# The bias of q, k and v as a two-row TensorE product in a kernel of two transformer-like layers

## Chip, cores and metric

One NeuronCore of a Trainium2 chip runs the whole program in one launch. The metric is the time of one execution on the device in microseconds; a run of several executions gives a median. Times inside an execution are microseconds from the start of its span in the profile.

## What is computed

Four blocks with residuals over x of 2048 tokens by 256: attention, a mixture of experts, a state-space block, and an MLP. The change lies in the first. Its attention is over the eight heads of a group within a token, not over tokens:

```python
x = x + _L0_attn_ref(_layernorm(x, axis=-1), Wq, bq, Wkv, bkv)

def _L0_attn_ref(x, Wq, bq, Wkv, bkv):
    q = (x @ Wq + bq).reshape(B, L, GROUPS, HPG, HEAD_DIM)
    kv = (x @ Wkv + bkv).reshape(B, L, GROUPS, 2, HEAD_DIM)
    k, v = (kv[:, :, :, 0], kv[:, :, :, 1])
    scores = jnp.einsum('blghd,blgd->blgh', q, k)[..., None] / math.sqrt(HEAD_DIM)
    ...
    return (attn * v[:, :, :, None, :]).reshape(B, L, EMBED_DIM)
```

q has 256 columns, k and v together 64, in 4 groups of 8 heads of 8, so a token's row of q, k and v is 320 wide.

## The kernel before

The 2048 tokens are 16 tiles of 128, four tiles to a chunk, so there are four chunks (c = 0 to 3). Every engine has its own program, written out by hand, and runs it in order; semaphores join the programs.

float32 products are made from two float32r halves: `mm3` (lines 387 to 391) adds high·high, high·low and low·high. For a tile of q, k and v that is six products, `xTh`/`xTl` (128 rows by 128 tokens) against `wqh`/`wql` (128 rows by 320 columns), into one PSUM bank; `qkv(c)` (line 1675) makes four tiles.

The way of a chunk through attention:

- SyncE loads X by chunks (lines 1040 and 1044), the constants `K` (1041), the weights of q, k and v (1042, through `stage`), then the bias, spread over 128 partitions (1045, 1046), all on one queue.
- VectorE: mean and variance (`moments_of_x`), the normed rows (`norm_scale`); TensorE transposes them (`pe_norm`, line 1666), ScalarE copies the high half `xTh` (line 1178), VectorE writes the low half `xTl` (`dve_rest`, line 1387).
- TensorE: `qkv(c)`. ScalarE copies each tile from PSUM into `qc` and `kvc` (`qkv_rows`, lines 1192 and 1193).
- VectorE, `scores(c)`: adds the bias to `kvc` and `qc` (1402, 1403), multiplies q by k into `prod` (1406), sums over the head (1408), finds the largest (1410) and subtracts it (1412).
- ScalarE: `exp(c)` (line 1185). VectorE, `attend(c)`: sum, reciprocal, weight (1418 to 1423).
- GpSimd, `attended(c)`: weight times v into `prod` (1107), then adds it to X (1110). Its program also writes the low halves of some weights (`split_low`, line 381: `wql`, `gtl`, `sgul`, `sdl`).
- VectorE: the moments of X after attention (`moments_after`), for the next block.

The orders that are written out, around the change:

- VectorE: moments 0, moments 1, normed rows 0, moments 2, normed rows 1, `xTl` 0, moments 3, normed rows 2, `xTl` 1, normed rows 3, scores 0, `xTl` 2, scores 1, `xTl` 3, attend 0, scores 2, attend 1, scores 3, moments after 0, attend 2, moments after 1, ...
- ScalarE: square roots 0 and 1, `xTh` 0, weights, root 2, `xTh` 1, root 3, copies 0, `xTh` 2, copies 1, `xTh` 3, a small weight, copies 2, exp 0, a weight (`sguh`), copies 3, exp 1, exp 2, exp 3, ...
- TensorE: transposes 0 and 1, products 0, transposes 2, products 1, transposes 3, products 2, products 3.
- GpSimd: `wql`, `gtl`, attended 0, `sgul`, attended 1, attended 2, `sdl`, attended 3.

The copies of chunk c go to `qc[c % 2]`, so they wait for the product of chunk c - 2. Line 1674 and after are TensorE's program, with `qkv(c)` called from line 1704.

Of the kernel before, what the change touches and what calls it, by code (L numbers as in the profile page):

```python
# [5 lines left out]
ALU = mybir.AluOpType  # L6
ACT = mybir.ActivationFunctionType
AX_X = mybir.AxisListType.X
F32 = mybir.dt.float32
F32R = mybir.dt.float32r  # L10
# [3 lines left out]
P = 128  # L14
# [3 lines left out]
TOKENS, DM = 2048, 256  # L18
# [3 lines left out]
TPC = CH // P  # L22
KT = DM // P
# [3 lines left out]
KV = 2 * HD * GROUPS  # L27

E, F, TOPK = 8, 176, 2
# [16 lines left out]
def build_program(nc, x, consts, wq, bq, wkv, bkv, gate_t, w_gu_t, w_down_t, sw_gu_t, sw_down_t, w_in, conv_w,  # L46
# [4 lines left out]
    with ExitStack() as ctx:  # L51
        def sem(name):
            return ctx.enter_context(nc.semaphore(name))

        def sb(name, shape, dt=F32, where=ctx):
            return where.enter_context(nc.sbuf_tensor(name, shape, dt))
# [9 lines left out]
        ones = sb("ones", [P, P])  # L66
# [13 lines left out]
        def region(allocate, size):  # L80

            with ExitStack() as r:
                base = nc.sbuf_base
                got = allocate(r)
                assert nc.sbuf_base - base <= size, (allocate.__name__, nc.sbuf_base - base, size)
            return got
# [37 lines left out]

        def attention_region(r):
            return (sb("wqh", [P, KT, DM + KV], F32R, r), sb("wql", [P, KT, DM + KV], F32R, r),
                    sb("bias_qkv", [P, DM + KV], F32, r), attention_rows(r, 0))

        def attention_rows(r, i):

            return (sb(f"qc{i}", [P, TPC, DM], F32, r), [sb(f"kvc{2 * i + j}", [P, TPC, KV], F32, r) for j in range(2)],
                    sb(f"att{i}", [P, 6, TPC * HEADS], F32, r))
# [2 lines left out]
            return [sb(f"prod{c}", [P, TPC, DM], F32, r) for c in range(NC)]  # L135

        def attention_rest(r):
            return attention_rows(r, 1)

        def shared_region(r):  # L140
            return ([sb(f"s_act{i}", [P, CH], F32, r) for i in range(3)],
# [15 lines left out]
        d1h = sb("d1h", [P, E, DM], F32R, moe)  # L157
        d1l = sb("d1l", [P, E, DM], F32R, moe)

        rows1 = region(attention_rest, 2 * E * DM * 4)  # L160
        qc, kvc, att = zip(rows0, rows1)
        kvc = kvc[0] + kvc[1]
        d2h = sb("d2h", [P, E, DM], F32R, moe)
# [92 lines left out]
        s_rstd, s_xhat, s_xT = sem("rstd"), sem("xhat_ready"), sem("xT_in_psum")  # L256
        s_xTh, s_xTl = sem("xT_high"), sem("xT_low")
        s_qkv, s_qkvb, s_prod, s_score = sem("qkv_in_psum"), sem("qkv_copied"), sem("qk_products"), sem("scores")
        s_biased = sem("qkv_biased")
        s_shift, s_exp, s_att, s_value, s_x1 = (sem("scores_shifted"), sem("scores_exp"), sem("attention_step"), sem("weighted_value"),  # L260
                                                   sem("x_after_attention"))
        s_lT, s_lcopy, s_logit, s_lshift, s_lexp, s_route = sem("logits_by_expert"), sem("logits_copied"), sem("logits"), sem("logits_shifted"), sem("logits_exp"), sem("route_step")
# [78 lines left out]
        def wait_split(eng, n):  # L341

            if n == W_OUT:
                eng.wait_ge(s_wolo, 1)
            elif LOADS_A <= n < LOADS_B:
                eng.wait_ge(s_elo, n - LOADS_A + 1)
            else:
                eng.wait_ge(s_wlo, n + (n < W_OUT) - (LOADS_B - LOADS_A) * (n >= LOADS_B))

        def stage_weights(eng, n):  # L350
            if n >= 2:
                wait_split(eng, n - 2)
            for _, _, dram, part in loads[n]:
                eng.dma_start(part, dram).then_inc(s_wld[n % 2], 16)
# [29 lines left out]
        def bc(ap, shape):  # L384
            return ap.broadcast_to(shape)

        def mm3(o, ah, al, bh, bl, first, last):

            nc.tensor.matmul(o, ah, bh, start=first, stop=False)  # L389
            nc.tensor.matmul(o, ah, bl, start=False, stop=False)  # L390
            return nc.tensor.matmul(o, al, bh, start=False, stop=last)  # L391
# [646 lines left out]
        @block.sync  # L1038
        def _(sp):
            sp.dma_start(X[:, 0:TPC, :], x_t[:, 0:TPC, :]).then_inc(s_xld[0], 16)  # L1040
            sp.dma_start(K[:], consts.rearrange("p (i n) -> p i n", i=5)).then_inc(s_const, 16)
            stage_weights(sp, 0)
            for c in range(1, NC):
                sp.dma_start(X[:, c * TPC:(c + 1) * TPC, :], x_t[:, c * TPC:(c + 1) * TPC, :]).then_inc(s_xld[c], 16)
            sp.dma_start(bias_qkv[:, 0:DM], bc(bq.rearrange("(o n) -> o n", o=1), [P, DM])).then_inc(s_bias, 16)
            sp.dma_start(bias_qkv[:, DM:], bc(bkv.rearrange("(o n) -> o n", o=1), [P, KV])).then_inc(s_bias, 16)
            stage_weights(sp, 1)
            for n in range(2, LOADS_A + 2):
                stage_weights(sp, n)
            xn_t = xn_dram.rearrange("(t p) d -> p t d", p=P)  # L1050
            for c in range(NC):
                sp.wait_ge(s_xhat, TPC * (NC + c + 1))
                sp.dma_start(xn_t[:, c * TPC:(c + 1) * TPC, :], xhat[:, c * TPC:(c + 1) * TPC, :]).then_inc(s_xst, 16)
            for n in range(LOADS_A + 2, LOADS_B):
                stage_weights(sp, n)

            sp.dma_start(nw[:], norm_w).then_inc(s_cload, 16)
            sp.dma_start(cw[:], conv_w.rearrange("p (m k) -> p m k", k=CONV)).then_inc(s_cload, 16)
            sp.dma_start(cb[:], conv_b).then_inc(s_cload, 16)
            for i, v in enumerate((a_neg, d_skip, dt_bias)):  # L1060
                sp.dma_start(head_row[:, i, :], bc(v.rearrange("(o n) -> o n", o=1), [P, NH])).then_inc(s_cload, 16)
            sp.wait_ge(s_dn, SLOT_TILES)
            for n in range(LOADS_B, LOADS_C):
                stage_weights(sp, n)
            if upto < 4:
                return

            sp.wait_ge(s_xtr, NT)
            for n in range(LOADS_C, LOADS_C + 2):
                stage_weights(sp, n)  # L1070
            sp.wait_ge(s_cur, 3 * NT)
            sp.dma_start(wv[0][:], w2_t.rearrange("(j p) d -> p j d", p=P)).then_inc(s_w2ld, 16)
            for n in range(LOADS_C + 2, LOADS_D):
                stage_weights(sp, n)
            for c in range(NC):
                sp.wait_ge(s_out, (c + 1) * TPC)
                sp.dma_start(out_t[:, c * TPC:(c + 1) * TPC, :], X[:, c * TPC:(c + 1) * TPC, :]).then_inc(s_stored, 16)
            sp.wait_ge(s_stored, 16 * NC)
# [91 lines left out]
        def norm_sqrt(act, n):  # L1170
            part = slice(n % NC * TPC, (n % NC + 1) * TPC)
            act.wait_ge(s_var, n + 1)
            nc.scalar.activation(std[:, part], var[:, part], ACT.Sqrt).then_inc(s_std, 1)
# [7 lines left out]
        def _(act):  # L1181
# [5 lines left out]
            def qkv_rows(c):  # L1187
                need(act, s_prod, c - 1)
                for i in range(TPC):
# [2 lines left out]
                    a(qc[c % 2][:, i, :], qkv_bank(t)[:, 0:DM], ACT.Copy)  # L1192
                    a(kvc[c][:, i, :], qkv_bank(t)[:, DM:DM + KV], ACT.Copy).then_inc(s_qkvb, 1)

            norm_sqrt(act, 0)
            norm_sqrt(act, 1)
            norm_high(act, 0)
# [193 lines left out]
        def _(dve):  # L1391
            v = nc.vector
            one = lambda ap: ap.rearrange("p (n o) -> p n o", o=1)

            def scores(c):

                (score, top, shift, _, _, _), (key, _) = attention_of(c)
                dve.wait_ge(s_qkvb, TPC * (c + 1))
                if c == 0:
                    dve.wait_ge(s_bias, 32)  # L1400
                q_rows, kv_rows = qc[c % 2][:], kvc[c][:]
                v.tensor_tensor(kv_rows, kv_rows, bc(bias_qkv[:, DM:].rearrange("p (o n) -> p o n", o=1), [P, TPC, KV]), ALU.add)
                v.tensor_tensor(q_rows, q_rows, bc(bias_qkv[:, 0:DM].rearrange("p (o n) -> p o n", o=1), [P, TPC, DM]),
                                ALU.add).then_inc(s_biased, 1)
                dve.wait_ge(s_biased, c + 1)
                v.tensor_tensor(heads_of(prod[c][:]), heads_of(qc[c % 2][:]), key, ALU.mult).then_inc(s_prod, 1)
                dve.wait_ge(s_prod, c + 1)
                v.tensor_reduce(score, prod[c][:].rearrange("p t (n d) -> p (t n) d", d=HD), AX_X, ALU.add).then_inc(s_score, 1)
                dve.wait_ge(s_score, 2 * c + 1)
                v.tensor_reduce(top, one(score), AX_X, ALU.max).then_inc(s_score, 1)  # L1410
                dve.wait_ge(s_score, 2 * c + 2)
                v.tensor_tensor(shift, score, top, ALU.subtract).then_inc(s_shift, 1)
# [12 lines left out]
            def moments_of_x(c):  # L1425
                dve.wait_ge(s_xld[c], 16)
                norm_moments(dve, c)
# [4 lines left out]


            moments_of_x(0)
            moments_of_x(1)
            norm_scale(dve, 0)
            moments_of_x(2)
# [233 lines left out]
        def _(pe):  # L1671
# [2 lines left out]

            def qkv(c):
                wait_split(pe, 0)
                pe.wait_ge(s_xTl, KT * (c + 1))
                for i in range(TPC):
                    t, cols = c * TPC + i, slice(i * P, (i + 1) * P)
                    need(pe, s_qkvb, t - 3)  # L1680
                    rows = qkv_bank(t)[:, 0:DM + KV]
                    for k in range(KT):
                        last = mm3(rows, xTh[:, c, k, cols], xTl[:, c, k, cols], wqh[:, k, :], wql[:, k, :], k == 0, k == KT - 1)
                    last.then_inc(s_qkv, 1)

            def router(c):
# [207 lines left out]
```

## Time and profile before

| | us |
|---|---|
| median of 3 runs | 708.95 (704.07 to 712.29) |
| the profiled execution | 710.79 |
| its span | 708.6 |
| TensorE busy | 566.8 (80%) |
| VectorE busy | 474.0 (67%) |
| ScalarE busy | 291.9 (41%) |
| GpSimd busy | 229.6 (32%) |

The shares are means over stages that have different limits: attention lies in the first 60 us or so, routing follows, the experts run from about 130 to 280, the state-space block to about 560 and the MLP to the end. What a change in attention is worth is read in attention. The timelines used below list instructions in order of time: start, duration, engine, line, operation, output, input, shape, and in square brackets the idle time ahead of it and what ended it.

### The profile page before, as it was taken

The page shows a single profiled execution, that of the slowest core. Times are in us where ns is not written, and L with a number is a line of the kernel's source. Part 1 is how long each engine was busy: PE and PEld are TensorE (multiplying, and loading weights), DVE is VectorE, ACT ScalarE, POOL GpSimd, SP SyncE. Part 2 cuts the span into 40 slices and gives each one's busy share as a digit, 9 for nine tenths or more (in the row PEclk, how much of TensorE's full clock was granted, in tenths as well). Part 3 has the DMA queues.
Part 4 walks back from the last instruction along what each step waited for, and adds up shares of the span by engine and source line. Part 5 has one row for each costly group of instructions (what it writes and reads, how often), then busy time and mean ns, then how long its engine had stood idle before and what let it go on. Part 6 is the DMA issues. An engine that isn't in the chain of part 4 may idle for free. (4 is left out here: it accounts for less than half of the span.)

```text
span 708.6 us, 9756 instructions
## 1 busy us (share of the span) xinstructions
PE 566.8 (80%) x3095; PEld 452.1 (64%) x3096; DVE 474.0 (67%) x934; ACT 291.9 (41%) x634; POOL 229.6 (32%) x182
## 2 busy tenths in 40 slices
PE   2721757799999995979878589999971597999997
PEld 1710436688888784757756356777650476889897
DVE  5999987444444247788874599999969854535341
ACT  2523442254454323777676334444441242423220
POOL 1075103043332043533000698788729300000000
PEclk9975786899999897799999899999995799999999
DMA  5211323033333322211000100000100000000001
GB/s 165 62 41 42 132 98 83 1 105 96 96 102 97 124 64 67 59 31 53 0 1 1 59 0 1 1 0 0 59 30 30 1 0 1 1 31 0 31 1 60
DMA packets 22640, 32.39 MB, mean 46 GB/s; under 512 B 3856, under 2 KB 18672, under 8 KB 22608
## 3 DMA queue, kind: packets, MB, share of 16 engines
q1 hardware_dynamic: 13584, 17.55, 7.7%
q0 software_dynamic: 3408, 9.31, 4.8%
q10 hardware_dynamic: 5616, 5.11, 2.1%
q8 instruction: 19, 0.31, 0.2%
q14 instruction: 13, 0.11, 0.1%
HBM read 22.66 MB, written 9.31 MB: 45 GB/s over the span
## 5 line engine op out<-in xcount | busy, mean ns | idle before, releaser
L1127 POOL DMA_INDIRECT gx<-normed_rows,row_i x39 | 38.4, 985 | 115.0 <-PE bank L1780 76.0
L1666 PE MATMUL bank<-K,xhat 128*128 128x128 f32 x128 | 25.8, 340 | 61.6 <-DVE xhat L1365 61.6
L389 PE MATMUL bank<-xTh,w1h 128*128 128x512 f32 x128 | 53.0, 414 | 16.7 <-DVE xTl L1387 15.6
L1666 PEld LDWEIGHTS bank<-K,xhat 128*128 128x128 f32 x128 | 18.3, 166 | 68.5 <-issue 59.0
L992 DVE TENSOR_TENSOR h_act<-h_act,bank 128x512 f32<-128x512 f32 x32 | 21.9, 687 | 54.1 <-ACT h_act L952 54.1
L1135 POOL DMA_INDIRECT xs<-slots_out,slot_i x32 | 35.6, 1112 | 65.2 <-DVE X L722 35.3
L696 POOL TENSOR_TENSOR R<-K,dts 128x1024 f32<-128x1024 f32 x16 | 31.2, 1948 | 69.2 <-DVE dts L817 69.2
L952 ACT ACTIVATE h_act<-bank 128x512 f32<-128x512 f32 x32 | 19.0, 598 | 78.4 <-PE bank L391 78.4
L391 PE MATMUL bank<-xTh,w1l 128*128 128x512 f32 x128 | 51.1, 399 | 0.0
L390 PE MATMUL bank<-xTl,w1h 128*128 128x512 f32 x128 | 50.9, 398 | 0.0
L745 DVE SCALAR_TENSOR_TENSOR cv<-xin,cw,cv 128x512 f32<-128x512 f32 x48 | 35.6, 744 | 16.7 <-ACT cv L570 16.7
L389 PEld LDWEIGHTS bank<-xTh,w1h 128*128 128x128 f32 x128 | 24.8, 194 | 23.5 <-issue 12.9
L516 PEld LDWEIGHTS bank<-xdt,Mt 128*128 128x128 f32 x256 | 30.7, 192 | 10.4 <-issue 8.2
L1611 DVE TENSOR_TENSOR gxl<-bank,gxh 128x256 fp32r<-128x256 f32 x39 | 16.5, 424 | 30.0 <-ACT gxh L1274 30.0
L390 PE MATMUL bank<-w2l,hh 128*128 128x256 f32 x128 | 36.2, 283 | 0.0
L391 PE MATMUL bank<-w2h,hl 128*128 128x256 f32 x128 | 36.2, 283 | 0.0
L389 PE MATMUL bank<-w2h,hh 128*128 128x256 f32 x128 | 36.2, 283 | 0.0
L508 PE MATMUL bank<-R,K 128*128 128x512 f32 x64 | 32.0, 625 | 0.9 <-POOL R L696 0.9
L516 PE MATMUL bank<-xdt,Mt 128*128 128x64 f32 x256 | 30.5, 272 | 2.5 <-DVE ya L870 2.5
L389 PE MATMUL bank<-guh,gxh 128*128 x78 | 28.6, 367 | 3.7 <-issue 2.9
L1365 DVE TENSOR_SCALAR xhat<-X,mv,rstd 128x256 f32<-128x256 f32 x64 | 31.1, 532 | 0.5
L1617 DVE TENSOR_TENSOR eg<-e_act,bank 128x176 f32<-128x176 f32 x39 | 13.2, 338 | 26.6 <-ACT e_act L1279 26.6
(281 smaller groups left out, 1860.7 us busy)
## 6 DMA issues: line engine op xcount, KB each, us to landing
slots_out<-yo ACTq DMA_DIRECT2D x39, 128.0 KB, 1.7
stage<-in_w_gu_t SPq DMA_DIRECT2D x4, 704.0 KB, 4.6
X<-in_x SPq DMA_DIRECT2D x4, 512.0 KB, 6.7
normed_rows<-xhat SPq DMA_DIRECT2D x4, 512.0 KB, 2.9
stage<-in_w_t SPq DMA_DIRECT2D x4, 512.0 KB, 3.5
out<-X SPq DMA_DIRECT2D x4, 512.0 KB, 2.9
stage<-in_w_in SPq DMA_DIRECT2D x2, 644.0 KB, 5.0
stage<-in_w_down_t SPq DMA_DIRECT2D x2, 512.0 KB, 4.1
```

The source lines that it names most:

```text
L389: nc.tensor.matmul(o, ah, bh, start=first, stop=False)
L390: nc.tensor.matmul(o, ah, bl, start=False, stop=False)
L391: return nc.tensor.matmul(o, al, bh, start=False, stop=last)
L508: last = nc.tensor.matmul(banks[1 + i][:], after, R[b][:, half_, :].rearrange("p h l -> p (h l)"), start=True, stop=True)
L516: last = nc.tensor.matmul(banks[3][:, h * HP:(h + 1) * HP], Mt[b][:, h, :], xdt[b][:, h, :], start=True, stop=True)
L696: g.tensor_tensor(R[b][:], bc(tri.rearrange("p (o l) -> p o l", o=1), full), bc(dts[:, 2, one, :].rearrange("p o h -> p h o"), full), ALU. ...
L745: v.scalar_tensor_tensor(cv[n % 3][:], xin[n % 3][:, k:k + CH], cw[:, m, k:k + 1], cv[n % 3][:], ALU.mult, ALU.add).then_inc(s_conv, 1)
L992: v.tensor_tensor(h_act[n % 3][:], h_act[n % 3][:], banks[2 + n % 2][:], ALU.mult).then_inc(s_hm, 1)
L1127: g.indirect_dma_start(gx[j % 4][:], None, xn_dram, bass.IndirectOffsetOnAxis(row_i[:, j:j + 1], 0)).then_inc(s_gx[j % 4], 16)
L1135: g.indirect_dma_start(got[t % 4][:, k, :], None, ys_dram, bass.IndirectOffsetOnAxis(slot_i[:, k, t:t + 1], 0)).then_inc(s_got[t % 4], 16)
L1365: nc.vector.tensor_scalar(xhat[:, t, :], X[:, t, :], mv[:, t, 0:1], rstd[:, t:t + 1], ALU.subtract, ALU.mult).then_inc(s_xhat, 1)
L1666: last = nc.tensor.transpose(norm_bank(n, k)[:, i * P:(i + 1) * P], xhat[:, c * TPC + i, k * P:(k + 1) * P], ident)
```

## The change

The bias is no longer added by VectorE to the copied rows. It is the first product of each tile's accumulation: two rows of ones (128 columns) against two rows of 320 columns, of which lane 0 holds the high half of the bias and lane 1 the low half. So a tile has seven products in place of six, and VectorE's two additions of each chunk are gone.

The two rows are made once: the bias is loaded onto two partitions, ahead of the first weights on SyncE's queue; ScalarE writes its high half (as its first instruction); VectorE, between the moments of chunk 0 and of chunk 1, makes the ones, a sign per lane (+1 and -1 from the identity), the bias on lane 1 alone, and from these the lane row. TensorE waits for it before its products.

```diff
-                    sb("bias_qkv", [P, DM + KV], F32, r), attention_rows(r, 0))
+                    sb("bias_qkv", [2, 2, DM + KV], F32, r), attention_rows(r, 0))
...
-            return attention_rows(r, 1)
+            return attention_rows(r, 1), sb("bias_r", [2, 2, DM + KV], F32R, r), sb("ones_r", [2, P], F32R, r), sb("sign", [2, 1], F32, r)
...
             sp.dma_start(K[:], consts.rearrange("p (i n) -> p i n", i=5)).then_inc(s_const, 16)
+            sp.dma_start(bias_qkv[:, 0, 0:DM], bc(bq.rearrange("(o n) -> o n", o=1), [2, DM])).then_inc(s_bias, 16)
+            sp.dma_start(bias_qkv[:, 0, DM:], bc(bkv.rearrange("(o n) -> o n", o=1), [2, KV])).then_inc(s_bias, 16)
             stage_weights(sp, 0)
             for c in range(1, NC):
                 sp.dma_start(X[:, c * TPC:(c + 1) * TPC, :], x_t[:, c * TPC:(c + 1) * TPC, :]).then_inc(s_xld[c], 16)
-            sp.dma_start(bias_qkv[:, 0:DM], bc(bq.rearrange("(o n) -> o n", o=1), [P, DM])).then_inc(s_bias, 16)
-            sp.dma_start(bias_qkv[:, DM:], bc(bkv.rearrange("(o n) -> o n", o=1), [P, KV])).then_inc(s_bias, 16)
...
+            act.wait_ge(s_bias, 32)
+            a(bias_r[:, 0, :], bias_qkv[:, 0, :], ACT.Copy).then_inc(s_bhigh, 1)
             norm_sqrt(act, 0)
...
                 dve.wait_ge(s_qkvb, TPC * (c + 1))
-                if c == 0:
-                    dve.wait_ge(s_bias, 32)
-                q_rows, kv_rows = qc[c % 2][:], kvc[c][:]
-                v.tensor_tensor(kv_rows, kv_rows, bc(bias_qkv[:, DM:].rearrange("p (o n) -> p o n", o=1), [P, TPC, KV]), ALU.add)
-                v.tensor_tensor(q_rows, q_rows, bc(bias_qkv[:, 0:DM].rearrange("p (o n) -> p o n", o=1), [P, TPC, DM]),
-                                ALU.add).then_inc(s_biased, 1)
-                dve.wait_ge(s_biased, c + 1)
                 v.tensor_tensor(heads_of(prod[c][:]), heads_of(qc[c % 2][:]), key, ALU.mult).then_inc(s_prod, 1)
...
             moments_of_x(0)
+            dve.wait_ge(s_const, 16)
+            dve.wait_ge(s_set, 1)
+            dve.wait_ge(s_bhigh, 1)
+            v.tensor_copy(ones_r[:], ones[0:2, :])
+            v.tensor_tensor(sign[:], ident[0:2, 0:1], ident[0:2, 1:2], ALU.subtract).then_inc(s_bsplit, 1)
+            v.tensor_scalar(bias_qkv[:, 1, :], bias_qkv[:, 0, :], ident[0:2, 1:2], None, ALU.mult).then_inc(s_bsplit, 1)
+            dve.wait_ge(s_bsplit, 2)
+            v.scalar_tensor_tensor(bias_r[:, 1, :], bias_r[:, 0, :].bitcast(F32), sign[:], bias_qkv[:, 1, :], ALU.mult, ALU.add).then_inc(s_bsplit, 1)
             moments_of_x(1)
...
                 wait_split(pe, 0)
+                pe.wait_ge(s_bsplit, 3)
                 pe.wait_ge(s_xTl, KT * (c + 1))
...
                     rows = qkv_bank(t)[:, 0:DM + KV]
+                    mm(rows, ones_r[:], bias_r[:, 1, :], start=True, stop=False)
                     for k in range(KT):
-                        last = mm3(rows, xTh[:, c, k, cols], xTl[:, c, k, cols], wqh[:, k, :], wql[:, k, :], k == 0, k == KT - 1)
+                        last = mm3(rows, xTh[:, c, k, cols], xTl[:, c, k, cols], wqh[:, k, :], wql[:, k, :], False, k == KT - 1)
```

## Rows read from the trace of the kernel before

**Rows 1.** Stretch: length, busy us of PE, PEld, DVE, ACT, POOL; clock, DMA.

```profile
9.00:90.00 81.00, 40.31 (x211) 30.03 (x212) 78.28 (x165) 31.01 (x75) 27.17 (x14) 0.79 0.24 74
```

**Rows 2.** Timeline of VectorE, first half: start us, us, instruction, idle before it.

```profile
8.95 1.41 DVE L1342 BATCH_NORM_STATS2 stats<-X 128x6 f32<-128x256 f32 x4 [2.67 <-DMA X<-in_x]
...
23.75 0.42 DVE L1402 TENSOR_TENSOR kvc<-kvc,bias_qkv 128x256 f32<-128x256 f32 x1
...
25.34 1.22 DVE L1406 TENSOR_TENSOR prod<-qc,kvc 128x1024 f32<-128x1024 f32 x1
...
28.38 1.28 DVE L1387 TENSOR_TENSOR xTl<-bank,xTh 128x512 fp32r<-128x512 f32 x2
...
35.71 0.29 DVE L1418 TENSOR_REDUCE att<-att 128x128 f32<-128x128 f32 x1 [0.23 <-ACT att L1185]
```

**Rows 3.** Timeline of ScalarE around the first exponential.

```profile
23.10 0.22 ACT L1193 ACTIVATE kvc<-bank 128x64 f32<-128x64 f32 x1
...
33.84 0.22 ACT L1193 ACTIVATE kvc<-bank 128x64 f32<-128x64 f32 x1
34.08 1.28 ACT L1185 ACT_TABLE_LOAD   x1
35.37 0.31 ACT L1185 ACTIVATE att<-att 128x128 f32<-128x128 f32 x1
```

**Rows 4.** Timeline of VectorE, second half.

```profile
37.23 0.42 DVE L1402 TENSOR_TENSOR kvc<-kvc,bias_qkv 128x256 f32<-128x256 f32 x1
37.57 2.98 DVE L1403 TENSOR_TENSOR qc<-qc,bias_qkv 128x1024 f32<-128x1024 f32 x1
40.59 3.24 DVE L1406 TENSOR_TENSOR prod<-qc,kvc 128x1024 f32<-128x1024 f32 x1
...
45.44 1.55 DVE L1412 TENSOR_TENSOR att<-att 128x128 f32<-128x128 f32 x1
...
58.61 0.28 DVE L1418 TENSOR_REDUCE att<-att 128x128 f32<-128x128 f32 x1
...
59.91 0.29 DVE L1423 TENSOR_TENSOR att<-att 128x128 f32<-128x128 f32 x1
```

**Rows 5.** Timeline of GpSimd, second half.

```profile
37.39 2.07 POOL L1107 TENSOR_TENSOR prod<-att,kvc 128x1024 f32<-128x1024 f32 x1 [8.19 <-DVE att L1423]
39.54 3.20 POOL L1110 TENSOR_TENSOR X<-X,prod 128x1024 f32<-128x1024 f32 x1
42.71 4.13 POOL L381 TENSOR_TENSOR sgul<-stage,sguh 128x1408 fp32r<-128x1408 f32 x1
```

**Rows 6.** DMA issues of the first 12 us: count, KB, us to landing.

```profile
stage<-in_wkv SPq DMA_DIRECT2D x1, 64.0 KB, 5.2
```

**Rows 7.** Timeline of TensorE in attention.

```profile
22.62 1.03 PE L1666 MATMUL bank<-K,xhat 128*128 128x128 f32 x8
23.41 0.39 PE L389 MATMUL bank<-wqh,xTh 128*128 128x320 f32 x1
...
27.01 1.04 PE L1666 MATMUL bank<-K,xhat 128*128 128x128 f32 x8
29.77 0.39 PE L389 MATMUL bank<-wqh,xTh 128*128 128x320 f32 x1 [1.72 <-POOL gtl L381]
```

**Rows 8.** Timeline of TensorE in the expert stage (48*128: a tile of 48 rows).

```profile
200.02 0.28 PE L391 MATMUL bank<-d1h,egl 128*128 x1
200.23 0.39 PE L389 MATMUL bank<-d2h,egh 48*128 x1
200.45 0.28 PE L390 MATMUL bank<-d2l,egh 48*128 x1
200.57 0.28 PE L391 MATMUL bank<-d2h,egl 48*128 x1
200.78 0.44 PE L1780 MATMUL bank<-K,gx 128*128 128x128 f32 x2
```

**Rows 9.** Granted clock in tenths, 40 slices of 17.7 us (the page, part 2).

```profile
PEclk9975786899999897799999899999995799999999
```

More of the change, by code:

```diff
@@ L158, in build_program @@
         d1l = sb("d1l", [P, E, DM], F32R, moe)
-        rows1 = region(attention_rest, 2 * E * DM * 4)
+        rows1, bias_r, ones_r, sign = region(attention_rest, 2 * E * DM * 4)
         qc, kvc, att = zip(rows0, rows1)
@@ L258, in build_program @@
         s_qkv, s_qkvb, s_prod, s_score = sem("qkv_in_psum"), sem("qkv_copied"), sem("qk_products"), sem("scores")
-        s_biased = sem("qkv_biased")
+        s_bhigh, s_bsplit = sem("bias_high"), sem("bias_split")
         s_shift, s_exp, s_att, s_value, s_x1 = (sem("scores_shifted"), sem("scores_exp"), sem("attention_step"), sem("weighted_value"),
```

## The prediction

> **What bounds the kernel now.** I read three views. First the busy time by stretch: from 9 us, when the second chunk of X has landed, to 90 us VectorE is busy for 78.28 of 81 us [rows 1]. So the attention stage runs at VectorE's pace, and an instruction taken from it there is worth its whole duration, as long as no other engine is then last. Second the timelines of VectorE, GpSimd, ScalarE and TensorE between 23 and 60 us, since the four bias additions and all that could be last in their place lie there. Third a stretch of TensorE in the expert stage, since a product of few rows between products of 128 rows doesn't occur in attention before the change, but does there. I number the chunks 0 to 3.
>
> The stage has two halves. In the first (chunks 0 and 1) GpSimd is nearly idle and VectorE goes from one instruction to the next. It is let go at 35.71 by the exponential of ScalarE [rows 2]. That exponential stands in ScalarE's program behind the copies of chunk **2**: the last one ends at 34.06 (33.84 + 0.22), then come a table load and the exponential, to 35.68 [rows 3]. So VectorE is only 0.2 us late for TensorE and ScalarE there: what it saves before 35.7 it can't keep, unless the copies of chunk 2 come sooner too.
>
> In the second half (37 to 60 us) VectorE and GpSimd take turns. The addition to q of chunk 2 begins at 37.57 and takes 2.98 us [rows 4], where the same size alone takes 1.22 (the product of chunk 0, 25.34 [rows 2]). GpSimd's product of chunk 0 ran from 37.39 to 39.46 [rows 5], and the addition ended 1.09 us after that. The next pair repeats it: GpSimd's X add ends at 42.74, VectorE's product, issued at 40.59, ends at 43.83, again 1.09 later. And GpSimd's X add ended 2.19 us after VectorE's addition, sgul (issued at 42.71) 3.01 us after VectorE's product [rows 4, 5]. So a VectorE operation with two SBUF inputs and a GpSimd operation exclude each other for whole instructions, and the one that waits is served next.
>
> **What the change removes.** Eight additions of VectorE. In chunk 0 the pair takes 25.34 - 23.75 = 1.59 us, in chunk 1 the same; in chunk 2 it takes 40.59 - 37.23 = 3.36 us, in chunk 3 about the same [rows 2, 4].
>
> **What it adds ahead.** Two bias loads of two rows are issued before the first weights, so the second chunk of X is issued about 1 us later. VectorE waits for that chunk for 2.67 us, up to 8.95 [rows 2]. The queue is full at that time: the 64 KB of Wkv, issued just ahead, land 5.2 us after their issue [rows 6], so a later issue mostly means less standing in the queue. I take 0.1 us, with 0 and 1 as ends. The four small VectorE operations lie in that gap of 2.67 us: 256 elements take 0.42 us [rows 2], 320 by proportion 0.53, four of them at most 2.1. They begin when ScalarE has copied the bias; should it be late, up to 1 us shows, which the same upper end covers. ScalarE's wait for the bias delays a square root whose result VectorE uses only after the gap.
>
> **What it adds on TensorE.** Sixteen products of two rows, 320 columns. A tile of six products goes on at (27.01 - 23.41) / 24 = 0.15 us a product [rows 7]. If the new one fitted in like the others, it would cost 0.15. But its two rows interrupt products of 128 rows. In the expert stage the 48-row products do so: from start to start the steady step is 0.12 us (200.45 to 200.57), but the last 128-row product before the switch takes 0.21 and the first 48-row product 0.22, so 0.09 + 0.10 is lost; on the way back it is 0.21 again (200.57 to 200.78), 0.09 lost, and another 0.10 by symmetry for the first 128-row product [rows 8]. A switch there and back costs 0.38 us, and a tile has one of each: 0.15 + 0.38 = 0.53 us, 2.1 us for a chunk of four tiles. The ends are 0.15 (nothing lost) and 1.1 (all of it doubled, for TensorE at its lower clock). I take 0.53, as the rows with few partitions are the nearest.
>
> The Trainium skill says the same in "TensorEngine Tiling (Array Packing)", Key Properties: a change of tiling mode, not just of tile, drains the TensorE. The other way speaks the Trainium skill in "TensorE: Matmul & The Clock Gate", section "Architectural detail: the array is 16× 32×32, not 1× 128×128": the queue pulls weight loads ahead of running matmuls. By the first the sum is the one below, by the second that of the first rival; the 48-row steps agree with the first.
>
> **First half, summed.** Copies of chunk 0 end at 23.32 (23.10 + 0.22 [rows 3]) + 2.1 = 25.4; VectorE, ready at 23.75, waits 1.7 us, more than the 1.59 it saved. Its product to the xTl of chunk 2 takes 28.38 - 25.34 = 3.04 us [rows 2], so that xTl is written from 28.5 to 29.8. On TensorE the transposes of chunk 3 move from 27.01 to 27.01 + 4.2 = 31.2, and the products of chunk 2 begin 0.79 us later (as 23.41 follows 22.62) at 32.0, no longer held by VectorE; before, they began at 29.77, where TensorE could have begun at 27.01 + 0.79 = 27.80, 2.0 us sooner [rows 7]. From there to the last copy it took 34.06 - 29.77 = 4.29 us, now 6.4: 38.4. With the 1.65 us to the end of the exponential (34.06 to 35.71) VectorE's attend of chunk 0 begins at 40.05, **4.3 us later than before**: 6.3 us of TensorE work less the 2.0 of slack.
>
> **Second half, summed** on the old clock, then moved by 4.3. The product of chunk 2 takes the addition's place at 37.23, ahead of GpSimd's product (37.39), and ends at 38.45. GpSimd's product follows, about 1.9 us: 40.35. VectorE's subtraction waits for it and ends 0.15 later (46.99 against 46.84 for sgul in [rows 4, 5]): 40.5. X add, 2.19: 42.7. VectorE's weight of chunk 1: 42.85. sgul, 3.01: 45.9. Product of chunk 3, 1.09: 46.95. GpSimd's product: 48.85. Subtraction: 49.0. X add: 51.2. VectorE's moments of the first chunk after attention have begun at 48.9; their last step waits for X add, and the sum, reciprocal and weight of chunk 2 follow: from 58.61 to 59.91 it was 1.30 us [rows 4], so the weight starts at 52.45. It was 59.91: **7.5 us earlier**. If VectorE went ahead of sgul with its product, it would be about 1 us more. The copies of chunk 3 end near 44.1, the exponential of chunk 1 near 44.4, and VectorE wants it at 44.8: just in time.
>
> Sum: 7.5 - 4.3 - 0.1 = 3.1 us earlier. After that the order is the old one, paced by VectorE, so the shift is kept. The profiled execution took 710.79 us (span 708.6): 707.7 for it. It is 1.84 above the median of 708.95, from which I predict 705.9. What a measurement can tell from no change is about 1%, 7.1 us.
>
> **Rivals.**
> 1. The switch is hidden and the product costs 0.15 us a tile. Then a chunk adds 0.6, three add 1.8 against 2.0 of slack, the first half ends 0.2 sooner, and 7.5 + 0.2 - 0.1 = 7.6 us are saved: 701.3, faster by 1.1%. For it: 128-row loads are hidden at 0.15 a step [rows 7]. Against it: the 48-row steps [rows 8]. Chance 0.15. The Trainium skill's "TensorE: Matmul & The Clock Gate", in the section named above, would have it so.
> 2. Slower: TensorE, broken up by the switches, stays at its lower clock (1.2 GHz) through chunks 0 to 2. Each step is then 320 columns / 1.2 GHz = 0.27 instead of 0.15 and a tile's addition about 1.1: a chunk takes 24 × 0.12 + 4.2 = 7.1 us longer, three 21 less 2.0 of slack, less 7.5: 11.5 us lost, 720. It decides from the point where three chunks take 9.5 us more, 0.8 a tile; to 1% slower it needs 1.4 a tile. For it: the granted clock falls to 0.5 in the fourth slice, in which TensorE stands for long [rows 9]. Against it: the expert stage has two such switches in every step and shows mostly 9 [rows 9]. Chance 0.10.
> 3. No gain: the second chunk of X or the small operations come 1 us late and a tile costs 0.65 to 0.8: 7.5 - (7.8 to 9.6 - 2.0) - 1 is 0.7 saved to 1.1 lost, 708.2 to 710. Chance 0.15.
>
> **The numbers.** The forecast, a tile's price of 0.4 to 0.65, gives 4.6 to 1.6 us saved, 704.3 to 707.3; chance 0.60. The range takes in rival 1 below and rival 3 with a little of the scatter above: 700.5 to 711. Faster by over 1% is rival 1, 0.15; slower by over 1% is rival 2 and some scatter, 0.12; within 1% 0.73.
>
> **What would show it.** Steps around the two-row products of 0.2 us and more, and tiles of about 1.4 us instead of 0.88 (right), or 1.03 (rival 1). VectorE idle ahead of the product of chunk 0 and 1 for copies, and ahead of L1418 of chunk 0, for 3 to 4 us (rival 1: none there). L1406 of chunk 2 at 1.22 us, and L1412 waiting for GpSimd. The second weights of attention about 3 us earlier on the clock. Steps of 0.27 beyond 22 us would show rival 2; moments of chunk 1 later than 9.1 us would show rival 3. The sum is wrong if GpSimd gets the pair before L1406 of chunk 2.

## The result, and the profile after

The changed kernel takes 712.9 us (median of 4 runs, 712.7 to 716.83) where the kernel before takes 706.51 beside it (4 runs, 703.4 to 712.29): ratio 1.0086, 95% interval 1.0047 to 1.0125. It is slower by 0.9%, and the time lies 1.9 us above the upper end of the range. The profiled execution took 712.82 us, its span 710.9. The same kernel again, 12 runs on another chip, gave 711.68 (708.39 to 721.43) against 709.03: ratio 1.0059 (1.0027 to 1.0092). Ratios and intervals leave out executions more than 1.5% above the fastest of the same kernel: one of these 12, and one of the 10 of e4; for e10, where it would be five of six, no ratio is given.

The stretch of [rows 1], with the same columns, in the trace after:

```profile
9.00:90.00 81.00, 52.70 (x229) 36.35 (x230) 66.91 (x155) 31.09 (x75) 26.15 (x14) 0.83 0.24 74
```

VectorE went from 78.28 to 66.91 us busy, 11.4 less. TensorE went from 40.31 to 52.70, 12.4 more; 16 more products at the forecast 0.53 would be 8.5. So work did leave VectorE, and more came to TensorE than it should. The timeline of VectorE after shows where that ends up (columns as in [rows 2]; L1401 is L1406 of before, L1413 is L1418, L1418 is L1423):

```profile
7.79 1.40 DVE L1344 BATCH_NORM_STATS2 stats<-X 128x6 f32<-128x256 f32 x4 [0.68 <-DMA X<-in_x]
...
27.29 1.23 DVE L1401 TENSOR_TENSOR prod<-qc,kvc 128x1024 f32<-128x1024 f32 x1 [4.59 <-ACT kvc L1193]
...
34.95 1.23 DVE L1401 TENSOR_TENSOR prod<-qc,kvc 128x1024 f32<-128x1024 f32 x1 [3.33 <-ACT kvc L1193]
...
43.08 0.29 DVE L1413 TENSOR_REDUCE att<-att 128x128 f32<-128x128 f32 x1 [3.81 <-ACT att L1185]
...
44.60 1.22 DVE L1401 TENSOR_TENSOR prod<-qc,kvc 128x1024 f32<-128x1024 f32 x1
...
50.12 4.16 DVE L1401 TENSOR_TENSOR prod<-qc,kvc 128x1024 f32<-128x1024 f32 x1
...
59.75 0.29 DVE L1418 TENSOR_TENSOR att<-att 128x128 f32<-128x128 f32 x1
```

VectorE now stands three times for TensorE's tiles by way of ScalarE: 4.59, 3.33 and 3.81 us. The attend of chunk 0 begins at 43.08 instead of 35.71 [rows 2], 7.4 us later. From there to the weight of chunk 2 (the two marks used from here on: **attend 0** and **the weight**) it is 59.75 - 43.08 = 16.67 us instead of 59.91 - 35.71 = 24.20 [rows 2, 4], 7.5 less. The two cancel: the weight stands 0.16 us earlier than before. Behind it lie 651.1 us here and 648.7 in the profile of before; two more profiles of the same changed kernel (e5, e12) have 647.1 and 646.9 there, and one more with the old attention (e11) 647.2, so those 2.4 us are scatter and not the change's.

The 7.4 us come from TensorE. Its timeline after, chunk 0 and the start of chunk 1:

```profile
16.84 0.60 PE L1686 MATMUL bank<-bias_r,ones_r 2*128 2x320 f32 x1
...
19.27 0.63 PE L1686 MATMUL bank<-bias_r,ones_r 2*128 2x320 f32 x1
19.83 0.64 PE L389 MATMUL bank<-wqh,xTh 128*128 128x320 f32 x1
20.27 0.47 PE L390 MATMUL bank<-wql,xTh 128*128 128x320 f32 x1
20.53 0.47 PE L391 MATMUL bank<-wqh,xTl 128*128 128x320 f32 x1
...
21.73 0.63 PE L1686 MATMUL bank<-bias_r,ones_r 2*128 2x320 f32 x1
...
26.52 1.91 PE L1669 MATMUL bank<-K,xhat 128*128 128x128 f32 x8
28.36 0.63 PE L1686 MATMUL bank<-bias_r,ones_r 2*128 2x320 f32 x1
...
30.08 0.41 PE L1686 MATMUL bank<-bias_r,ones_r 2*128 2x320 f32 x1
30.41 0.42 PE L389 MATMUL bank<-wqh,xTh 128*128 128x320 f32 x1
30.67 0.31 PE L390 MATMUL bank<-wql,xTh 128*128 128x320 f32 x1
30.82 0.31 PE L391 MATMUL bank<-wqh,xTl 128*128 128x320 f32 x1
...
31.49 0.41 PE L1686 MATMUL bank<-bias_r,ones_r 2*128 2x320 f32 x1
```

In chunk 1 the steps between 128-row products are 0.15 us (30.67 to 30.82), the level of 2.4 GHz, and a tile takes 31.49 - 30.08 = 1.41. In chunk 0 they are 0.26 (20.27 to 20.53), the level of 1.2 GHz, and a tile takes 21.73 - 19.27 = 2.46. The eight transposes behind it take 1.91 instead of 1.03 [rows 7]. The trace's record of the granted clock rises at 29.12. In the kernel before it rose at 20.26, 2.3 us into chunk 0, and there the steps go from 0.27 to 0.15. Timeline of TensorE before:

```profile
17.99 0.61 PE L389 MATMUL bank<-wqh,xTh 128*128 128x320 f32 x1
...
19.73 0.47 PE L389 MATMUL bank<-wqh,xTh 128*128 128x320 f32 x1
20.00 0.43 PE L390 MATMUL bank<-wql,xTh 128*128 128x320 f32 x1
20.26 0.32 PE L391 MATMUL bank<-wqh,xTl 128*128 128x320 f32 x1
20.42 0.31 PE L389 MATMUL bank<-wqh,xTh 128*128 128x320 f32 x1
20.56 0.31 PE L390 MATMUL bank<-wql,xTh 128*128 128x320 f32 x1
```

The clock column of the stretch (0.79 in [rows 1], 0.83 here) doesn't show the late rise: what lies ahead of the record's first entry counts as 1.00 in it, so that 17 to 26.5 us reads 1.00 although the steps there are 0.27. Early in a kernel only the steps tell the level.

### The profile page after: what moved, and what is told of

It is laid out like the page before. It is cut to its first block and busy times, and to the rows that moved or that the text cites. A ratio compares the mean times of both kernels' runs of the same rounds, so it can differ in the third digit from the quotient of the medians.

```text
span 710.9 us, 9789 instructions
## 1 busy us (share of the span) xinstructions
PE 582.4 (82%) x3111; PEld 462.4 (65%) x3112; DVE 464.9 (65%) x930; ACT 293.8 (41%) x636; POOL 227.9 (32%) x182
```

## The experiments

**The theory**: a two-row product costs a tile 0.53 us wherever TensorE is at 2.4 GHz, and beside that the sixteen of them, coming every 1.4 to 2.5 us, put off the rise of the clock, so that chunk 0 and its transposes run at 1.2 GHz. **The rivals**: the seventh product as such is too much work; another part of the change (bias loads, small operations) is late; the low clock alone, without the change of tile shape, is the whole loss.

The first four kernels ran on one chip, with 708.9 us (16 runs) for the kernel before.

**e1: the same product with 128 rows.** The bias is loaded onto 128 partitions; all lanes but two are zeros.

```diff
-sb("bias_r", [2, 2, DM + KV], F32R, r), sb("ones_r", [2, P], F32R, r)
+sb("bias_r", [P, 2, DM + KV], F32R, r), sb("ones_r", [P, P], F32R, r)
-sp.dma_start(bias_qkv[:, 0, 0:DM], bc(..., [2, DM]))
+sp.dma_start(bias_qkv[:, 0, 0:DM], bc(..., [P, DM]))
```

> The bias product has 128 rows (lanes 2 to 127 are zero) in place of two, so nothing else changes but the number of rows; the bias is loaded onto 128 partitions. Theory (the two rows make TensorE change its mode, which costs 0.38 us a tile and keeps it at 1.2 GHz through chunk 0): no step above 0.2 us around the bias product once the clock is up, a tile of 1.03 us, the clock up about 3 us after the first product of chunk 0, VectorE's L1413 of chunk 0 at about 34.5 us instead of 43.1, and about 8 us less than before, ratio 0.989. Rival (a seventh product with its own start costs this much whatever its rows): L1413 stays near 43 and the ratio near 1.009.

703.78 us, ratio 0.9935 (0.9905 to 0.9965): faster than before, with the same number of products as the change. Timeline of TensorE of this kernel, end of chunk 0:

```profile
24.96 0.31 PE L1686 MATMUL bank<-bias_r,ones_r 128*128 128x320 f32 x1
25.11 0.31 PE L389 MATMUL bank<-wqh,xTh 128*128 128x320 f32 x1
...
25.98 1.04 PE L1669 MATMUL bank<-K,xhat 128*128 128x128 f32 x8
```

The seventh product costs its 0.15 us here, and the tile takes 1.02, transposes 1.04. Attend 0 comes at 38.31, not at the expected 34.5: the wide bias load holds X up (e7 has the same product without it). The timeline of VectorE has

```profile
10.91 1.41 DVE L1344 BATCH_NORM_STATS2 stats<-X 128x6 f32<-128x256 f32 x4 [0.68 <-DMA X<-in_x]
...
38.31 0.29 DVE L1413 TENSOR_REDUCE att<-att 128x128 f32<-128x128 f32 x1 [2.28 <-ACT att L1185]
```

the second chunk 3.1 us later than in the change (10.91 against 7.79), and attend 0 still 4.8 us sooner. So the seventh product isn't too much; its two rows are.

**e2: the product left out**, everything else of the change kept. The bias is then missing from q, k and v.

```diff
-mm(rows, ones_r[:], bias_r[:, 1, :], start=True, stop=False)
-last = mm3(..., False, k == KT - 1)
+last = mm3(..., k == 0, k == KT - 1)
```

> The change without the bias product: the bias is left out of q, k and v. Theory (TensorE's price is in attention, VectorE's saving of 7.5 us in the second half is real and is kept to the end): L1413 of chunk 0 at about 33 to 34 us, the second weights (L1418 of chunk 2) about 9 us earlier than before, ratio 0.986 to 0.988. Rival (the saving is lost after attention, in the experts or later): the second weights 9 us earlier, but the ratio 0.995 or more.

699.35 us, ratio 0.9862 (0.9819 to 0.9905). Timeline of VectorE:

```profile
33.09 0.29 DVE L1413 TENSOR_REDUCE att<-att 128x128 f32<-128x128 f32 x1 [1.81 <-ACT att L1185]
...
49.76 0.29 DVE L1418 TENSOR_TENSOR att<-att 128x128 f32<-128x128 f32 x1
```

The loads and the small operations, all still there, cost nothing that shows: attend 0 is 10.0 us sooner than in the change, from the product alone. The second half is again 49.76 - 33.09 = 16.67.

**e3: product and additions both.** VectorE adds a tile of zeros where it used to add the bias.

```diff
+v.tensor_tensor(kv_rows, kv_rows, bc(zero_b[:, DM:]...), ALU.add)
+v.tensor_tensor(q_rows, q_rows, bc(zero_b[:, 0:DM]...), ALU.add).then_inc(s_biased, 1)
```

> The two-row product of the change, and VectorE's additions put back with a tile of zeros: only what the change adds. Theory: L1413 of chunk 0 at about 43 us as in the change, the second half as long as before, so the second weights about 7 us later than before and the ratio near 1.011. Rival (the product's price is hidden and the loss comes from elsewhere): ratio below 1.004.

718.78 us, ratio 1.0155 (1.0075 to 1.0235). Timeline of VectorE:

```profile
42.87 0.29 DVE L1423 TENSOR_REDUCE att<-att 128x128 f32<-128x128 f32 x1 [2.21 <-ACT att L1188]
...
44.72 2.98 DVE L1408 TENSOR_TENSOR qc<-qc,zero_b 128x1024 f32<-128x1024 f32 x1
...
67.08 0.29 DVE L1428 TENSOR_TENSOR att<-att 128x128 f32<-128x128 f32 x1
```

The two halves come apart: attend 0 is as late as in the change (42.87), the second half as long as before (67.08 - 42.87 = 24.21). The product sets the first half, the additions the second, and neither mends the other.

**e4: the change, with TensorE kept busy ahead of chunk 0** by transposes of a constant into a bank that nobody reads.

```diff
+keep_busy(22)                               # 22 transposes
 pe_norm(pe, 0)
+keep_busy(5)
-pe_norm(pe, 1)
+pe_norm(pe, 1, lambda i: keep_busy(2))     # 2 after each of three tiles
```

> The change, with transposes of a constant into an unused bank ahead of chunk 0 (22 before the first transposes of X, 5 behind them, 2 after each of three of the next), so that TensorE stands less before its first products. Theory (3 us of the loss is that TensorE stays at 1.2 GHz through chunk 0): steps of 0.15 from the first tile on, chunk 0 in 5.6 us instead of 9.8, L1413 of chunk 0 at about 39 us, ratio 0.995 to before and 0.994 to the change. Rival (the low level comes from the two-row products alone): chunk 0 as slow as in the change, same time.

704.86 us, ratio 0.9929 (0.9905 to 0.9952). Timeline of TensorE:

```profile
5.09 4.71 PE L1710 MATMUL bank<-K 128*128 128x128 f32 x22 [5.09 <-DMA K<-in_consts]
...
16.85 0.38 PE L1688 MATMUL bank<-bias_r,ones_r 2*128 2x320 f32 x1 [0.52 <-DVE xTl L1389]
...
18.23 0.41 PE L1688 MATMUL bank<-bias_r,ones_r 2*128 2x320 f32 x1
...
19.64 0.41 PE L1688 MATMUL bank<-bias_r,ones_r 2*128 2x320 f32 x1
...
22.36 1.03 PE L1669 MATMUL bank<-K,xhat 128*128 128x128 f32 x8
```

The clock rises at 9.43, during the transposes, and stays up. Chunk 0 now has the forecast price: tiles of 1.41 (18.23 to 19.64), 5.5 us for the chunk where the change took 26.52 - 16.84 = 9.7. Attend 0 comes at 37.73 and the weight at 54.40. With the two-row products untouched, 5.4 of the 7.4 us are gone. So the low clock is most of what attend 0 loses against before. It is not all of what the products cost: without them (e2) attend 0 is at 33.09, 4.6 us sooner still.

The next four ran on another chip, 709.03 us (23 runs) for the kernel before. One of them, the change unaltered (e5), is the second measurement given at the top.

> The changed kernel once more. What is left open: the second weights (L1418 of chunk 2) came 0.16 us earlier than before, and yet its span was 2.3 us longer. Theory (behind the second weights nothing is slower; executions differ by 2 us either way in where TensorE's clock falls): the second weights near 59.7 us, the rest of the span between 646 and 651 us as in the other kernels, ratio 1.000 to 1.007. Rival (the change costs something behind attention): the rest 651 us again, ratio 1.006 to 1.010.

Its clock rises at 27.89, attend 0 comes at 42.55 and the weight at 59.23.

**e6: the four two-row products of a chunk together**, each into its own bank, ahead of the chunk's 24 others.

```diff
 for i in range(TPC):
-    t, cols = c * TPC + i, slice(i * P, (i + 1) * P)
+    t = c * TPC + i
     need(pe, s_qkvb, t - 3)
-    rows = qkv_bank(t)[:, 0:DM + KV]
-    mm(rows, ones_r[:], bias_r[:, 1, :], start=True, stop=False)
+    mm(qkv_bank(t)[:, 0:DM + KV], ones_r[:], bias_r[:, 1, :], start=True, stop=False)
+for i in range(TPC):
+    t, cols = c * TPC + i, slice(i * P, (i + 1) * P)
```

> The four two-row products of a chunk are issued together ahead of its 24 others, into their four banks: as many products as in the change, but one change of mode there and back a chunk in place of four. Theory (the change of mode costs, not the product of two rows): steps of about 0.15 us between the two-row products once the clock is up, 0.38 lost once a chunk, the clock up within about 4 us of the first product, L1413 of chunk 0 at 35 to 37 us, ratio 0.989 to 0.993. Rival (each product of two rows is slow by itself): steps of 0.33 or more between them, L1413 of chunk 0 above 41, ratio above 1.0.

704.53 us, ratio 0.9955 (0.9923 to 0.9987). Timeline of TensorE:

```profile
16.81 1.40 PE L1685 MATMUL bank<-bias_r,ones_r 2*128 2x320 f32 x4
...
24.50 0.84 PE L1685 MATMUL bank<-bias_r,ones_r 2*128 2x320 f32 x4
25.27 0.42 PE L389 MATMUL bank<-wqh,xTh 128*128 128x320 f32 x1
...
28.89 1.04 PE L1669 MATMUL bank<-K,xhat 128*128 128x128 f32 x8
```

The same products, in the same number, with one switch there and back a chunk instead of four: chunk 1 takes 28.89 - 24.50 = 4.39 us instead of 4 × 1.41 = 5.64. Three switches spared save 1.25, 0.42 each, where the prediction had 0.38. And the clock rises at 22.08, within chunk 0: what TensorE did ahead of the rise was a run of 128-row products, from 18.14 on, without a switch among them. It came 5.3 us after the chunk's first product, not within the expected 4, and the ratio is above the 0.993 expected. Attend 0 comes at 36.60, as expected.

**e7: 128 rows without the wide load.** As e1, but the bias is loaded onto two lanes as in the change, and GpSimd clears the other lanes early.

```diff
+g.memset(bias_r[:, 1, :].bitcast(F32), 0.0).then_inc(s_zero, 1)
-a(bias_r[:, 0, :], bias_qkv[:, 0, :], ACT.Copy)
+a(bias_r[0:2, 0, :], bias_qkv[:, 0, :], ACT.Copy)
+dve.wait_ge(s_zero, 1)
-v.scalar_tensor_tensor(bias_r[:, 1, :], ...)
+v.scalar_tensor_tensor(bias_r[0:2, 1, :], ...)
```

> 128 rows as in e1, but the bias is loaded onto two lanes as in the change and GpSimd clears the other lanes at the start, so that the second chunk of X isn't held up (10.9 us in e1, 7.8 in the change). Theory: moments of chunk 1 at 7.8 us, L1413 of chunk 0 at about 35 us, the second weights at about 52 us, ratio 0.989. Rival (what e1 lost ahead is hidden by TensorE): as e1, L1413 at 38, ratio 0.993.

700.32 us (695.83 to 701.52), ratio 0.9886 (0.984 to 0.9933). It beats both kernels. Timelines of TensorE, then of VectorE:

```profile
18.89 0.32 PE L1689 MATMUL bank<-bias_r,ones_r 128*128 128x320 f32 x1
...
19.92 0.31 PE L1689 MATMUL bank<-bias_r,ones_r 128*128 128x320 f32 x1
```

```profile
7.83 1.41 DVE L1346 BATCH_NORM_STATS2 stats<-X 128x6 f32<-128x256 f32 x4 [0.56 <-DMA X<-in_x]
...
34.28 0.29 DVE L1415 TENSOR_REDUCE att<-att 128x128 f32<-128x128 f32 x1 [2.28 <-ACT att L1187]
...
50.95 0.29 DVE L1420 TENSOR_TENSOR att<-att 128x128 f32<-128x128 f32 x1
```

A tile takes 1.03 us, the 0.88 of before and one step of 0.15, and the clock rises at 18.88 by itself. The weight comes 9.0 us sooner than before. The time is near the 701.3 of rival 1, which left the switch out; rival 1 had the weight 7.6 us sooner.

**e8: e7 with the transposes of e4.**

```diff
+keep_busy(22)
 pe_norm(pe, 0)
+keep_busy(5)
-pe_norm(pe, 1)
+pe_norm(pe, 1, lambda i: keep_busy(2))
```

> e7 with the transposes of e4 ahead of chunk 0. Theory: no switch and no step at the lower clock, L1413 of chunk 0 at about 33.6 us (33.1 without any bias product in e2), the second weights at 50.3 us, ratio 0.986. Rival (the clock doesn't matter once the switch is gone): as e7.

700.35 us, ratio 0.9876 (0.9822 to 0.993): no difference to e7. The clock is up from 10.61, and attend 0 comes at 34.12 where e7 has 34.28. Once the switch is gone, a rise at 10.61 instead of 18.88 is worth nothing that can be measured here.

**e9 and e10: before and after, cut behind the router logits**, to see attention alone: the program stores X there and ends, and the experts and all that follows are left out.

```diff
-out, upto=9):
+out, upto=1):
+if upto < 2:
+    sp.wait_ge(s_x1, NC)
+    sp.dma_start(out_t, X[:]).then_inc(s_stored, 16)
```

> The kernel before, cut behind the router's logits: X after attention is stored and the program ends, so the experts and all that follows are left out. Together with e10 it shows how much of the change's time lies up to there, over many executions. About 90 us of span in every execution.

> The changed kernel with the same cut. Theory A (the loss that the two profiled executions don't show in attention lies in attention in the other executions, as the rise of TensorE's clock falls differently): the median 2 to 4 us above e9, with a spread of some us. Theory B (attention is even with before, as in the profiled executions, and the loss comes behind it): within 0.7 us of e9, with a spread under 1 us.

Before: 92.29 us, five runs within 92.17 to 92.48. The change: 97.62, its six runs 92.17, 93.78, 97.59, 97.64, 103.19 and 104.18. So the changed attention reaches the old time at best, and otherwise loses up to 12 us. In its profiled execution (97.64) the clock rose at 39.71, behind all of chunk 1, against 21.92 in the cut kernel before, and the weight came at 64.35 against 59.71: 4.6 of the 5.2 us between the two spans. The other five executions have no trace, so that their times differ for the same reason is not shown.

**e11: the kernel before, with its bias loads held** until the last chunk of X has landed, to see whether it is these loads, which the change moved, that set when the second chunk of X comes.

```diff
+sp.wait_ge(s_xld[NC - 1], 16)
 sp.dma_start(bias_qkv[:, 0:DM], bc(...))
```

> The kernel before, but SyncE issues the two bias loads only when the last chunk of X has landed. Theory (the 160 KB of spread-out bias share the queue with the chunks of X, so the change freed the second chunk by 1.2 us by shrinking them): the moments of chunk 1 begin near 7.8 us as in the change, not at 8.95. Rival (the order of issue or chance did it): 8.9 again.

708.97 us (708.3 for the kernel before beside it). Timeline of VectorE:

```profile
8.16 1.41 DVE L1343 BATCH_NORM_STATS2 stats<-X 128x6 f32<-128x256 f32 x4 [1.89 <-DMA X<-in_x]
```

8.16 instead of 8.95 [rows 2] would speak for the loads, but e9, whose loads stand in the old place, has 7.94. The instant scatters by a microsecond from execution to execution in the old order, and the experiment doesn't settle it. Attend 0 came at 35.53 (35.51 in e9): of the 0.8 us by which X came earlier, 0.2 are carried to it. In both the clock rose later than before, at 21.72 and 21.92.

**e12: the change, profiled once more**, to see whether the late rise of e10 occurs in the whole kernel.

> One more look at the changed kernel, for the place of the clock's rise. Theory A: a rise later than 29 us goes with second weights later than 59.7 us, by about 1.5 us for 3.4 us; theory B: the second weights stay within 0.7 us of 59.5 wherever the rise is.

713.66 us, clock up at 40.43. Timelines of TensorE, then of VectorE:

```profile
35.90 0.63 PE L1686 MATMUL bank<-bias_r,ones_r 2*128 2x320 f32 x1
...
38.23 1.91 PE L1669 MATMUL bank<-K,xhat 128*128 128x128 f32 x8
...
41.64 0.41 PE L1686 MATMUL bank<-bias_r,ones_r 2*128 2x320 f32 x1
...
43.04 0.41 PE L1686 MATMUL bank<-bias_r,ones_r 2*128 2x320 f32 x1
```

```profile
48.12 0.29 DVE L1413 TENSOR_REDUCE att<-att 128x128 f32<-128x128 f32 x1 [4.80 <-ACT att L1185]
...
64.78 0.29 DVE L1418 TENSOR_TENSOR att<-att 128x128 f32<-128x128 f32 x1
```

It does: two chunks and two sets of transposes at 1.2 GHz, the weight at 64.78, 5 us later than in the first profile and than before. How many of the executions without a trace are like this one isn't on record.

The whole kernels side by side, from their profiles (us). The second half doesn't move with anything but the additions; the first half moves with the rise and with the rows of the bias product (in e1 with the late X too).

| kernel | median | clock rises | attend 0 | the weight | between them |
|---|---|---|---|---|---|
| before | 708.95 | 20.26 | 35.71 | 59.91 | 24.20 |
| before, bias loads held (e11) | 708.97 | 21.72 | 35.53 | 59.74 | 24.21 |
| the change | 712.9 | 29.12 | 43.08 | 59.75 | 16.67 |
| the change, e5 | 711.68 | 27.89 | 42.55 | 59.23 | 16.68 |
| the change, e12 | 713.66 | 40.43 | 48.12 | 64.78 | 16.66 |
| e1, 128 rows | 703.78 | 24.04 | 38.31 | 54.98 | 16.67 |
| e2, no product | 699.35 | 19.95 | 33.09 | 49.76 | 16.67 |
| e3, product and additions | 718.78 | 28.60 | 42.87 | 67.08 | 24.21 |
| e4, transposes | 704.86 | 9.43 | 37.73 | 54.40 | 16.67 |
| e6, four together | 704.53 | 22.08 | 36.60 | 53.27 | 16.67 |
| e7, 128 rows, zeroed | 700.32 | 18.88 | 34.28 | 50.95 | 16.67 |
| e8, e7 with transposes | 700.35 | 10.61 | 34.12 | 50.77 | 16.65 |

## Why the prediction was wrong

- **The bound, and what is removed: right.** Second half forecast 16.74 us (35.71 to 52.45 on the old clock), measured 16.65 to 16.68 in the nine profiles of the table that have no additions. VectorE went ahead of GpSimd's product with L1401 of chunk 2 (1.22 us at 44.60), and the 4.16 us of chunk 3 are the wait for sgul: 3.19 from 50.01, ended 1.08 before the product did, as the 1.09 of before.
- **The price of a tile at 2.4 GHz: right.** 0.53 forecast; 1.41 - 0.88 measured in chunk 1 and, in e4, in chunk 0. The drain at a change of tiling mode that the Trainium skill states in "TensorEngine Tiling (Array Packing)", Key Properties, agrees with the trace: 1.41 us a tile with two rows, 1.03 with 128 rows (e7), and 0.42 for each switch spared in e6. That weight loads are pulled ahead, by the Trainium skill's "TensorE: Matmul & The Clock Gate", section "Architectural detail: the array is 16× 32×32, not 1× 128×128", agrees with the 128-row product alone, whose load shows nowhere in its step of 0.15 (e1).
- **The work ahead: mis-sized.** X was to come 0.1 us later and came 1.16 sooner (7.79 for 8.95). Why isn't settled (e11). The four small operations fit into the gap, as forecast: L1433 to L1437 are over at 7.11.
- **The failed step is "First half, summed".** It took the chunks' own time from before and added 2.1 us each, as if the clock rose where it had risen. It gave attend 0 at 40.05; measured 43.08. The 3.03 between, piece by piece: chunk 0 took 26.52 - 16.84 = 9.68 instead of 4.63 + 2.1 (the 17.99 to 22.62 of before, and the products), 2.95 more; the transposes of chunk 2 took 1.84 instead of 0.79, 1.05 more; chunk 1 and the next transposes 0.3 more; the start came 1.15 earlier; chunk 2 took 0.16 less, and the rest nothing. So the two pieces at 1.2 GHz are 4.0 us, a little more than the whole gain of 3.1. In e12, where chunk 1 is low too, another 5.0. Of the 5.1 us by which the profiled execution missed the 707.7 forecast for it, these pieces make 2.9 at the weight; the 2.4 behind attention have no cause on record.
- **Rival 2 was this mechanism, and was given 0.10.** It had the clock low through chunks 0 to 2; low were chunk 0 in the first profile and chunks 0 and 1 in e12. Its price a tile of 1.1 us was also the measured order: 2.46 - 6 × 0.27 = 0.84 more than six steps. What stood against it was the clock in the expert stage with its switches. There a switch there and back comes every 2.46 us (195.85 to 198.31 from one step's first product to the next's), as often as in chunk 0 of the change, so how often was a fair comparison. What differs is the level that they meet: the expert stage is at 2.4 GHz already, and so are chunks 1 to 3 of the first profile, which hold it with a switch every 1.41 us. Chunk 0 starts at 1.2 GHz, and the trace of before shows it: its steps are 0.27 until 20.26. The question was not whether switches bring the clock down but whether they keep it from rising, and no row of before answered that.
- **The size is shown only in part.** The first profile has the weight 0.16 us sooner than before, with the rise at 29.12; e5 0.68 sooner, with the rise at 27.89; e12 4.87 later, with the rise at 40.43; e10 4.64 later than e9, with the rise at 39.71. The losses of 2.7 and 6.4 us in the two measurements of the whole kernel would fit a mixture of such executions, but where the clock rose in the executions without a trace is not on record, and why the rise varies stays open.

## What to carry to other kernels

A product of few rows put between 128-row products is paid twice: for the switch (0.4 us there and back here), and, where TensorE is just coming up, with the clock of everything until it rises. Give the small operand 128 rows with zeros in the spare lanes: this took the same change from 0.6 to 0.9% slower to 1.1% faster, for one memset. When costing an edit on TensorE early in a kernel, first read in the steps where the clock rises, and ask what the edit does to the work ahead of that point.

## What the runs showed that was not expected

- Switches put off the clock's rise. TensorE has no idle time from 16.84 to 28.36 in the change, and yet the rise comes 12.3 us after the first product of chunk 0. Without switches it came 2.0 to 4.9 us after it (e7 2.0, before 2.3, e2 3.1, e1 4.1, e11 4.5, e9 4.9); with one switch there and back a chunk, 5.3 (e6), little later than that. With the two-row products in every tile it also varies, from 11 to 23 us after.
- The price of a two-row product with its switch grows with the slow clock: 2.46 - 1.62 (six steps of 0.27) against 1.41 - 0.88, 0.84 against 0.53 a tile.
- Transposes that nobody reads, 22 in 4.71 us, raise the clock: it is up at 9.43, and still up when chunk 0 comes, 7.4 us later, with 11 more among the transposes in between.
- VectorE's second half of attention is the same in every kernel without the additions (16.65 to 16.68), though it begins anywhere from 33.09 to 48.12, while the 647 to 651 us behind it scatter by 4 us in the same kernel.
